# Turning over the third product of a graph layer: z becomes the stationary operand, columns of A.T move

**Profile.** How to read it: one execution, slowest core, us unless ns; L and a number is a source line. 1 busy time by engine, 2 the same in 40 slices (tenths; PEclk the granted TensorE clock), 3 DMA queues, 4 the chain that set the end, 5 groups by cost and what they waited for, 6 DMA issues and landing times.

```text
span 177.0 us, 1932 instructions
## 1 busy us (share of the span) xinstructions
PE 163.2 (92%) x704; PEld 130.6 (74%) x704; DVE 84.5 (48%) x141; ACT 77.2 (44%) x134; POOL 29.6 (17%) x55
## 2 busy tenths in 40 slices
PE   0059999999999999999999999999999999999992
PEld 0047888888888888876788888888888888876781
DVE  0577588888889875934135054151340521501101
ACT  2778699999999937822504203032030310300000
POOL 1137835654542500000000000000000000000000
PEclk9999999999999999999999999999999999999999
DMA  5999999999983000000016931010110101101011
GB/s 174 408 415 408 406 413 407 360 354 367 338 256 83 4 0 0 0 0 0 4 34 162 402 147 59 0 63 0 59 59 0 59 4 59 59 0 59 0 34 59
DMA packets 8745, 25.29 MB, mean 143 GB/s; under 512 B 877, under 2 KB 1133, under 8 KB 8737
## 3 DMA queue, kind: packets, MB, share of 16 engines
q1 hardware_dynamic: 8305, 24.49, 37.8%
q10 hardware_dynamic: 432, 0.69, 1.1%
HBM read 22.26 MB, written 2.77 MB: 141 GB/s over the span
## 4 chain that ended last, share of the span: by engine, by line
PE 92%; DMA 3%; DVE 2%; POOL 1%; issue 1%; ACT 0%; SPq 0%; POOLq 0%; DVEq 0%
PE bank L495 92%; DMA AT<-in_adj_t_dram 3%; DVE S L357 1%; ACT g L296 0%; POOL power L222 0%; DVE y_out L448 0%; POOL S L213 0%; SPq L165 0%; DVE g_scale L391 0%; DVE base L366 0%; DVE part_sums L362 0%; DVEq L356 0%; POOLq L221 0%; POOLq L205 0%
## 5 line engine op out<-in xcount | busy, mean ns | idle before, releaser
L495 PE MATMUL bank<-g,ring 128*128 128x512 f32 (+1 forms) x352 | 82.5, 397 | 10.7 <-ACT g L296 10.7
L495 PEld LDWEIGHTS bank<-g,ring 128*128 128x128 f32 (+1 forms) x352 | 65.9, 188 | 26.9 <-issue 10.7
L495 PE MATMUL bank<-z,ring 128*128 128x512 f32 (+1 forms) x352 | 80.8, 391 | 0.0
L495 PEld LDWEIGHTS bank<-z,ring 128*128 128x128 f32 (+1 forms) x352 | 64.7, 184 | 15.9
L303 ACT CAST ring<-AT 128x1408 fp32r<-128x1408 f32 (+1 forms) x11 | 14.6, 1324 | 47.6 <-PE bank L495 47.6
L448 DVE TENSOR_TENSOR y_out<-bank,x_res 128x512 f32<-128x512 f32 (+1 forms) x11 | 7.6, 691 | 52.2 <-PE bank L495 45.3
L431 DVE TENSOR_TENSOR ring<-AT,ring 128x1280 fp32r<-128x1280 f32 (+1 forms) x11 | 15.8, 1440 | 6.0 <-ACT ring L303 6.0
L375 DVE SCALAR_TENSOR_TENSOR S<-S,AT 128x1354 f32<-128x1354 f32 (+1 forms) x11 | 17.2, 1560 | 0.8 <-POOL S L213 0.8
L396 DVE TENSOR_TENSOR ring<-S,ring 128x1024 fp32r<-128x1024 f32 x10 | 12.3, 1227 | 6.9 <-ACT ring L285 6.9
L308 ACT ACTIVATE z<-bank,d_scale 128x512 fp32r<-128x512 f32 (+1 forms) x12 | 7.4, 691 | 14.4 <-PE bank L495 14.4
L213 POOL TENSOR_TENSOR S<-S,eye 128x128 f32<-128x128 f32 x10 | 8.9, 886 | 19.3 <-DMA S<-in_adj_dram 15.0
(11 more groups left out here) (42 smaller groups left out, 37.3 us busy)
## 6 DMA issues: line engine op xcount, KB each, us to landing
AT<-in_adj_t_dram SPq DMA_DIRECT2D x10, 677.0 KB, 6.0
S<-in_adj_dram SPq DMA_DIRECT2D x10, 677.0 KB, 7.4
x_in<-in_x_dram SPq DMA_DIRECT2D x11, 256.0 KB, 4.2
x_res<-in_x_dram SPq DMA_DIRECT2D x1, 2560.0 KB, 9.8
out_dram<-y_out SPq DMA_DIRECT2D x10, 256.0 KB
S<-in_adj_dram ACTq DMA_DIRECT2D x2, 256.0 KB, 4.3
AT<-in_adj_t_dram SPq DMA_DIRECT2D x2, 256.0 KB, 4.9
AT<-in_adj_t_dram SPq DMA_DIRECT2D x1, 507.8 KB, 6.5
```

The source lines that it names most:

```text
L495: return nc.tensor.matmul(dst, stationary, rhs[0:r, parts[1], :], start=first, stop=final)
```

**Timings so far.**

- median of 3 runs: 178.81 us (178.81 to 180.22)
- profiled execution: 178.74 us, span 177.0 us
- PE busy: 163.2 us (92% of the span), 704 matmuls
- weight loads busy: 130.6 us (74%), 704 loads
- DVE busy: 84.5 us (48%)
- ACT busy: 77.2 us (44%)
- POOL busy: 29.6 us (17%)
- granted TensorE clock: 1.00 (2.4 GHz) over the span

**Computes.**

```python
h = jnp.maximum(_layernorm(x, axis=-1), 0.0)
x = x + _L0_gnn_ref(h, adj, adj)          # Coefficient2 = A = adj, x = h

def _L0_gnn_ref(x, Coefficient2, A):
    adj = adjacent_mat((A + A.T) * 0.5)   # + identity, then D^-1/2 ( . ) D^-1/2
    y = Coefficient2 @ adj
    return y @ x
```

**Patch.** The third stage is turned over. For each 128-column block j of z (four of them, DB = D // P), z is now the stationary operand and columns of A.T move, so the matmul gives the output transposed: 128 of the 512 features as PSUM partitions and output rows along the free dimension. The 1354 output rows are cut into three spans of 468, 468 and 418 columns. A ring slot holds three pieces of 468 columns (head and rest) in place of one block column, nine pieces in all; one piece is one k block of one span, and it serves the four blocks j, that is 12 matmuls (8 for the tail block). The residual is loaded from a transposed copy of x, and the output is written transposed and turned back on the host. Span 0 and span 2 use banks 4 to 7, span 1 banks 0 to 3. In the last span the four blocks j share pieces k = 0 to 5 as before, and then each j finishes k = 6 to 10 by itself.

The core of the diff (names such as `head_column`, `rest_column` and `column` keep only their part for the second stage):

```diff
-    N, D = out.shape
+    D, N = out_t.shape
-    THIRD = [*range(NB - 2), NB - 1, NB - 2]
+    DB = D // P
+    PIECE = 468
+    PER_SLOT = 3
+    SPANS = [(c0, min(PIECE, N - c0)) for c0 in range(0, N, PIECE)]
+    K_SPLIT = 6
...
+        def out_bank(span, j):
+            return bank[4 * ((span + 1) % 2) + j][:, 0:SPANS[span][1]]
+
+        def wait_piece_free(engine, q):
+            if q < PIECES:
+                engine.wait_ge(chunk_used, C_SECOND + q // PER_SLOT)
+                return
+            span, k = divmod(q - PIECES, NB)
+            if k == FULL:
+                engine.wait_ge(out_ready, (span + 1) * DB)
+            else:
+                engine.wait_ge(piece_used, span * FULL + k + 1)
...
-            sp.dma_start(x_res[:, 0:FULL, :], x[0:FULL * P, :].rearrange("(k p) d -> p k d", p=P)
-                         ).then_inc(res_done, 16)
-            sp.dma_start(x_res[:, FULL, :], x[FULL * P:NB * P, :]).then_inc(res_done, 16)
...
+            sp.dma_start(x_res[:, :, :], x_t.rearrange("(j p) n -> p j n", p=P)).then_inc(res_done, 16)
+            for c, (c0, w) in enumerate(SPANS):
+                for j in range(DB):
+                    sp.wait_ge(drained, NB + c * DB + j + 1)
+                    sp.dma_start(out_t[j * P:(j + 1) * P, c0:c0 + w], y_out[:, j, c0:c0 + w]).then_inc(out_done, 16)
...
+            def head_piece(q):
+                k, c0, w, both = piece(q)
+                wait_piece_free(act, q)
+                nc.scalar.copy(both[:, 0, 0:w], AT[:, k, c0:c0 + w]).then_inc(heads, 1)
...
+            def rest_piece(q):
+                k, c0, w, both = piece(q)
+                dve.wait_ge(heads, C_THIRD + q + 1)
+                if k < FULL:
+                    nc.vector.tensor_tensor(both[:, 1, 0:w], AT[:, k, c0:c0 + w], both[:, 0, 0:w].bitcast(f32),
+                                            ALU.subtract).then_inc(rests, 1)
...
-            dve.wait_ge(res_done, 32)
-            for j in range(NB):
-                result(j)
-                if j + len(SECOND) < NB:
-                    rest_column(C_THIRD + j + len(SECOND))
+            dve.wait_ge(res_done, 16)
+            for q in range(PIECES, NPIECES):
+                span, k = divmod(q - PIECES, NB)
+                if k == FULL:
+                    results(span)
+                rest_piece(q)
+            results(len(SPANS) - 1)
...
+            def third(span, k, j):
+                _, _, w, both = piece(span * NB + k)
+                ways = ((0, 0), (0, 1), (1, 0)) if k < FULL else ((0, 0), (1, 1))
+                for parts in ways:
+                    r = MIX if parts == (1, 1) else P
+                    last = nc.tensor.matmul(out_bank(span, j), z[0:r, k, parts[0], j * P:(j + 1) * P],
+                                            both[0:r, parts[1], 0:w], start=k == 0 and parts == (0, 0),
+                                            stop=k == FULL and parts == ways[-1])
+                return last
...
+            for span in range(len(SPANS)):
+                for k in range(NB if span < final else K_SPLIT):
+                    pe.wait_ge(rests, C_THIRD + span * NB + k + 1)
...
+                    for j in range(DB):
+                        last = third(span, k, j)
...
+            pe.wait_ge(rests, C_THIRD + NPIECES)
+            for j in range(DB):
+                for k in range(K_SPLIT, NB):
+                    last = third(final, k, j)
+                last.then_inc(out_ready, 1)
```

More of the change, by code:

```diff
@@ L5, with graph_layer @@
 P = 128
-def graph_layer(nc: bass.Bass, x: bass.AP, A: bass.AP, AT_in: bass.AP, out: bass.AP):
+def graph_layer(nc: bass.Bass, x: bass.AP, A: bass.AP, AT_in: bass.AP, x_t: bass.AP, out_t: bass.AP):
     f32 = mybir.dt.float32
@@ L30, in graph_layer @@
     X, Y = FULL, NB
-    T64 = 64
     LO = 8
@@ L136, in graph_layer @@
         drained = sem("drained")
+        piece_used = sem("piece_used")
+        out_ready = sem("out_ready")
         C_SECOND = FULL + 1
         C_THIRD = C_SECOND + len(SECOND)
-        NCHUNKS = C_THIRD + NB
+        PIECES = PER_SLOT * SLOTS
+        NPIECES = len(SPANS) * NB
         def wait_slot(engine, c):
@@ L149, in column, with piece @@
         def column(c):
[L151 to L155, removed]
+            i = SECOND[c - C_SECOND]
+            return (i - LO) * P, cols_of(i)
+        def piece(q):
+            span, k = divmod(q, NB)
+            c0, w = SPANS[span]
+            slot = (C_SECOND + q // PER_SLOT) % SLOTS
+            at_col = q % PER_SLOT * 2 * PIECE
+            both = ring.rearrange("p s t c -> p s (t c)")[:, slot, at_col:at_col + 2 * PIECE]
+            return k, c0, w, both.rearrange("p (t c) -> p t c", t=2)
+        def out_bank(span, j):
[9 more added lines that the diff above has]
+                engine.wait_ge(piece_used, span * FULL + k + 1)
         block = ctx.enter_context(nc.Block())
@@ L299, in head_column @@
             def head_column(c):
-                source, c0, cols = column(c)
+                c0, cols = column(c)
                 wait_slot(act, c)
                 v = ring[:, c % SLOTS, 0, :].rearrange("p (k c) -> p k c", c=P)
-                nc.scalar.copy(v[:, :, 0:cols], source[:, 0:NB, c0:c0 + cols]).then_inc(heads, 1)
+                nc.scalar.copy(v[:, :, 0:cols], S_hi[:, 0:NB, c0:c0 + cols]).then_inc(heads, 1)
+            def head_piece(q):
+                k, c0, w, both = piece(q)
+                wait_piece_free(act, q)
+                nc.scalar.copy(both[:, 0, 0:w], AT[:, k, c0:c0 + w]).then_inc(heads, 1)
             def z_evac(i, src):
@@ L345, in _ @@
                 z_evac(i, bank[s])
-                head_column(C_THIRD + s)
-            for m in range(len(SECOND), NB):
-                head_column(C_THIRD + m)
+                for q in range(s * PER_SLOT, (s + 1) * PER_SLOT):
+                    head_piece(q)
+            for q in range(PIECES, NPIECES):
+                head_piece(q)
         @block.vector
@@ L442, in z_rest, with results @@
                                                op1=ALU.subtract).then_inc(drained, 1)
[L444 to L449, removed]
+            def results(span):
+                c0, w = SPANS[span]
+                for j in range(DB):
+                    dve.wait_ge(out_ready, span * DB + j + 1)
+                    nc.vector.tensor_tensor(y_out[:, j, c0:c0 + w], out_bank(span, j), x_res[:, j, c0:c0 + w],
+                                            ALU.add).then_inc(drained, 1)
             add_first_rows()
@@ L483, in _ @@
                 z_rest(i, bank[s], so_far)
-                rest_column(C_THIRD + s)
-            dve.wait_ge(res_done, 32)
-            for j in range(NB):
-                result(j)
-                if j + len(SECOND) < NB:
-                    rest_column(C_THIRD + j + len(SECOND))
+                for q in range(s * PER_SLOT, (s + 1) * PER_SLOT):
+                    rest_piece(q)
+            dve.wait_ge(res_done, 16)
+            for q in range(PIECES, NPIECES):
+                span, k = divmod(q - PIECES, NB)
+                if k == FULL:
+                    results(span)
+                rest_piece(q)
+            results(len(SPANS) - 1)
         @block.tensor
@@ L515, in tail_step, with second @@
                     product(bank[i][:, :], X, i * P, P, g[:, FULL], MIX, (1, 1), False, True).then_inc(bank_done, 1)
-            def output(c, dst, m, operand, order):
+            def second(c, dst, m):
                 pe.wait_ge(rests, c + 1)
[L519 to L525, removed]
+                for k in range(NB):
                     ways = ((0, 0), (0, 1), (1, 0)) if k < FULL else ((0, 0), (1, 1))
                     for parts in ways:
-                        last = product(dst, c, k * P, m, operand[:, k], MIX if parts == (1, 1) else P, parts,
-                                       at_k == 0 and parts == (0, 0), at_k == NB - 1 and parts == ways[-1])
+                        last = product(dst, c, k * P, m, g[:, k], MIX if parts == (1, 1) else P, parts,
+                                       k == 0 and parts == (0, 0), k == FULL and parts == ways[-1])
                 last.then_inc(chunk_used, 1)
+            def third(span, k, j):
[7 more added lines that the diff above has]
+                return last
             for k in range(FULL):
@@ L536, in _ @@
                 pe.wait_ge(drained, s + 1)
-                output(C_SECOND + s, bank[s][0:cols_of(i), :], cols_of(i), g, range(NB))
+                second(C_SECOND + s, bank[s][0:cols_of(i), :], cols_of(i))
             pe.wait_ge(drained, LO)
[L539 to L543, removed]
+            final = len(SPANS) - 1
+            for span in range(len(SPANS)):
+                for k in range(NB if span < final else K_SPLIT):
+                    pe.wait_ge(rests, C_THIRD + span * NB + k + 1)
+                    if span == 0 and k == LO:
+                        pe.wait_ge(drained, LO + 1)
+                    if span == 0 and k == FULL - 1:
```

(23 more changed lines are left out.)

19 lines of the change are left out of this document (9 added, 10 removed).

**Predicted.** The prediction took TensorE's unbroken run of matmuls as the bound. From a median of 178.81 us, -2.38 us from the third stage's steps and -0.14 us at the end gave 176.2 us, range 175.3 to 178.1 us.

**Effect.** New time over old: 0.9878, so faster.

The changed kernel took 177.42 us, median of 4 runs (176.88 to 177.77), against 179.51 us of the kernel before (178.81 to 181.11, 4 runs): a ratio of 0.9878 with a 95% interval of 0.984 to 0.9916. Six more runs beside eleven of the kernel before gave 0.9869 (0.9833 to 0.9906). The forecast was 176.2 us within 175.3 to 178.1.

What follows compares the result with a forecast made beforehand.

Steps and rivals of the forecast that it cites:

- The bound: Whole kernel: time is the number of matmuls times their step on TensorE; helpers count only if they fall behind.
- The step: Third stage: columns at 2.4 GHz plus a fixed 15.7 ns per matmul, 210.7 and 189.8 ns; -2.38 us.
- The alternative by columns: Third stage: the 15.7 ns grow with the columns, steps 209.3 and 187.0 ns, gain 3.1 us; chance 25%.
- The floor of the load: Third stage: shortest step before the weight load shows, put at 170 ns or, by the recorded load, 204 ns.
- load floor in the last span: Rival, last span: 418-column steps rise to 204 ns, 1.8 us lost, 178.0 us; chance 9%.
- the load's own cycle of 229 ns: Rival, third stage: the load already sets the step, 32 more matmuls cost +7.3 us, 186.0 us; chance 6%.
- Loads adding to the step: Rival, third stage: each further load costs its recorded 188 ns, +3.1 us net, 181.7 us; chance 2%.
- TensorE running dry at a span change: Rival, span changes: DVE's four additions hold back the next pieces, two blocks of 2.6 us, 181.4 us; chance 3%.
- The end: After the matmuls: last matmul -0.04 us, last addition -0.10 us, output DMA unchanged within -0.3 to +0.3 us.
- The sum: Whole kernel: -2.38 - 0.14 = -2.52 us, giving 176.2 us, 1.5% faster.
- three slower rivals: Third stage: load sets the step, loads add to it, or TensorE runs dry; 186.0, 181.7, 181.4 us; together 11%.
- The waits for the late blocks of z: Third stage: waits move from matmuls 24 and 27 to 96 and 108, over 15 us later, gaining nothing.

Runs made afterwards that it cites:

- before_418: The kernel before, third stage not turned over, moving operand cut from 512 to 418 columns, 94 output features left out; 167.87 us.
- four_spans: The changed kernel with its third stage in four spans of 340, 340, 340 and 334 columns, 512 matmuls; 178.37 us.
- no_split: The changed kernel with K_SPLIT = FULL instead of 6, the blocks j sharing pieces further into the last span; 177.55 us, ratio 0.9894.
- wide_spans: The changed kernel with spans of 512, 512 and 330 columns and two larger pieces to a ring slot; 178.18 us.

**Why the prediction was right, step by step.**

- **The bound.** Right: no idle time on TensorE in the stage, and ACT and DVE wait for it.
- **The step.** Right in kind, a little low. Forecast 210.7 and 189.8 ns, measured 211.4 to 211.7 and 190.8 ns. What exceeds columns / 2.4 is 16.4 to 16.7 ns at 468 columns, 15.5 at 418 in the shared part, 18.2 to 18.3 at 418 in one bank (the changed kernel and before_418), 14.3 at 340, 14.9 at 334 and 17.4 at 330. It does not grow with the columns, so it belongs to the matmul, though it is no single constant. The alternative by columns, to which I gave 25%, misses the three narrow widths by 4 to 7 ns. The run of matmuls fell by 80.78 - 78.78 = 2.00 us, where -2.38 and -0.04 us were forecast. Of the 0.4 us that are missing, some 0.25 us are 1 ns in each of the 256 steps at 468 columns, and 0.15 us the 2.7 ns by which the 56 block-by-block steps of the last span exceed 189.8 ns. The 72 shared ones came out as forecast. The prediction had taken one share for both orders; at 512 columns they do not differ either (in the kernel before 229.0 ns in the third stage, one bank for each block, and 228.9 ns in the first, whose matmuls change bank each time), and why they do at 418 no run shows.
- **The floor of the load.** The conclusion held, that it lies below 190 ns, but both upper bounds lay far above what was found: 204 ns by the recorded duration and 170 ns by the first load, against 111.7 ns for a load and its matmul in a row of them. The first load was timed from a standing start, in the slow opening steps; in a row they follow one another faster.
- **The rivals.** four_spans rules out the load floor in the last span, and also the load's own cycle of 229 ns. Loads adding to the step are out as well: 32 more of them came with 2.00 us less. TensorE running dry at a span change: the idle column shows none.
- **The end.** The addition and the output DMA took 175.2 - 172.24 = 2.96 us after the last matmul against 177.0 - 173.87 = 3.13 us: -0.17 us, forecast -0.10 us. no_split shows that this rests on the split of the last span: without it the end is 0.7 us longer.
- **The sum.** -2.00 - 0.17 = -2.17 us in the trace and 177.42 - 179.51 = -2.09 us in the timed runs, forecast -2.52 us. The time itself lies 1.2 us above the 176.2 us forecast. Some 0.7 us of that come from the kernel before, which took 179.51 us in these runs and 178.81 us in those that the forecast started from; the rest is the gain that fell short. That the time still lies in the range is in part luck, because the upper end had been set for a load floor in the last span, which did not show.
- **Slips.** The three slower rivals add up to 11%, but slower was given 10%. The waits for the late blocks of z moved to 96, 108 and 120 matmuls of the stage, the tail block's from 27 to 120 and not 108. Neither changes the forecast.

**What to carry to other kernels.**

Where matmuls follow one another without a gap, the price of a tiling is its moving columns at the clock's rate plus a fixed share (here 14 to 18 ns, and 20 in the slower of the two patterns below) for each matmul, so turn a product over when that lowers the total columns by more than the added matmuls' shares: here the 74-row block had cost a full 512 columns for each of its matmuls. Keep each matmul's step above the floor that a row of load and matmul pairs has, and find that floor by a narrow test; a single load's recorded duration does not give it. Finish the last sums one after another, so that only one addition and one output transfer stand behind the last matmul; here the profile shows 0.6 us for it, and the timed runs cannot tell it from none.

**What the runs showed that was not expected.**

- **Two patterns of step.** In the kernel before, the first stage stepped at (40.44 - 0.39) / 175 = 228.9 ns from 19.78 us on:

```profile
19.78 40.44 PE L495 MATMUL bank<-g,ring 128*128 128x512 f32 x176
```

  The same code stepped so in eight of the ten traces. In before_418 the first stage stepped at 233.4 ns, and in wide_spans it changed over on the way, at about 23 us: first (8.64 - 0.39) / 36 = 229.2 ns, then the 233.4 ns shown above. The untouched second stage of wide_spans is back at (22.63 - 0.39) / 97 = 229.3 ns:

```profile
14.24 8.64 PE L541 MATMUL bank<-g,ring 128*128 128x512 f32 x37
69.75 22.63 PE L541 MATMUL bank<-g,ring 128*128 128x512 f32 x98
```

  So one execution can hold both patterns, each at a granted clock of 1.00. Over the 256 matmuls of the first stage the difference is 1.2 us. It may be part of why the kernel before ranges over 1.7 us (178.73 to 180.41 us); what chooses the pattern stays open.
- **The slow opening varies.** The first matmuls after the idle start are (2.76 - 0.63) / 5 = 426 ns apart, which is 512 columns at the lower level of 1.2 GHz, although the row of that stretch gives a granted clock of 1.00 (a timeline row, then a window as above, with TensorE alone):

```profile
11.25 2.76 PE L495 MATMUL bank<-g,ring 128*128 128x512 f32 x6
11.30:13.90 2.60, 2.60 (x8) 1.00 1.04 424
```

  Between 10.6 and 15.5 us the kernel before fitted 14 matmuls:

```profile
10.68 5.14 PE L495 MATMUL bank<-g,ring 128*128 128x512 f32 x14 [10.68 <-ACT g L296]
```

  and the changed kernel 12 in the same 5 us:

```profile
10.73 5.00 PE L541 MATMUL bank<-g,ring 128*128 128x512 f32 x12 [10.73 <-ACT g L323]
```

  The change does not touch this stretch, so a difference of some 0.4 us between two profiles that starts here says nothing about it.
